# Softmax rows split into two fp16 parts in SBUF before the transposes, and the scores of the unit two ahead issued before them

**Profiler page.** The page is one execution under the profiler, slowest core; times in us unless marked ns, Lnnn a source line. Parts: engine busy times, 40 slices in busy tenths (PEclk is TensorE's granted clock), DMA queues, the critical chain, the costliest instruction groups (busy, mean ns, idle before and its releaser), DMA issues.

```text
span 411.5 us, 13256 instructions
## 1 busy us (share of the span) xinstructions
PE 368.3 (90%) x4541; PEld 281.0 (68%) x4541; DVE 303.6 (74%) x974; ACT 239.2 (58%) x623; POOL 182.5 (44%) x312
## 2 busy tenths in 40 slices
PE   0769989999998999899999989998998999998596
PEld 0346768667776867687677768676766988983366
DVE  7865868878877878687787778877887568818752
ACT  1454676676667666766766676677677620218250
POOL 3724453737363554537363645545387400305110
PEclk9998999999999999999999999999999999999899
DMA  8802130321223040303213130210101050000002
GB/s 242 231 15 54 22 88 19 88 51 54 62 62 88 0 105 18 88 20 85 63 42 76 47 88 0 69 21 12 30 9 25 12 195 2 2 0 2 0 26 78
DMA packets 39307, 22.53 MB, mean 55 GB/s; under 512 B 8176, under 2 KB 39024, under 8 KB 39280
## 3 DMA queue, kind: packets, MB, share of 16 engines
q1 hardware_dynamic: 38464, 21.77, 19.6%
q10 hardware_dynamic: 816, 0.39, 0.3%
HBM read 16.39 MB, written 1.05 MB: 42 GB/s over the span
## 4 chain that ended last, share of the span: by engine, by line
issue 36%; POOL 26%; PE 21%; DVE 9%; ACT 4%; POOLq 1%; DMA 1%; DVEq 0%; ACTq 0%
POOL pr L396 8%; POOL wsp L391 6%; POOL wsc L386 6%; POOL wsp L388 6%; PE ss L1231 5%; PE pj L1231 4%; PE oo L1384 3%; PE pj L1097 2%; DVE ot L1049 1%; PE oo L1162 1%; DMA x_sb<-_attn_hidden_states_dram 1%; DVE tq L986 1%; PE ss L1121 1%; DVE bn L664 1%; PE tp L1085 1%
## 5 line engine op out<-in xcount | busy, mean ns | idle before, releaser
L396 POOL TENSOR_TENSOR pr<-pr,ri 128x208 f32<-128x208 f32 x128 | 68.3, 534 | 149.2 <-DVE ri L761 149.1
L527 ACT ACTIVATE pr<-ssc,mn 128x208 f32<-128x208 f32 x128 | 60.2, 470 | 80.4 <-DVE mn L752 80.4
L1097 PE MATMUL pj<-xT,wsp 128*128 128x512 f16 x384 | 97.0, 390 | 4.2 <-DVE q L742 2.7
L828 DVE TENSOR_TENSOR pt<-tp,pt 128x256 f16<-128x256 f32 x128 | 53.2, 416 | 39.8 <-ACT pt L541 37.2
L1121 PEld LDWEIGHTS ss<-k,q 128*128 128x128 f16 x1152 | 61.2, 98 | 1.5
L1121 PE MATMUL ss<-k,q 128*128 128x128 f16 (+2 forms) x1152 | 61.2, 194 | 0.0
L1097 PEld LDWEIGHTS pj<-xT,wsp 128*128 128x128 f16 x384 | 34.3, 99 | 38.6 <-issue 3.9
L541 ACT ACTIVATE pt<-tp 128x256 f16<-128x256 f32 x128 | 47.7, 372 | 16.7 <-PE tp L1139 16.7
L752 DVE CUSTOM_DVE_ANT_0 ssc<-ss,mask,sc 128x208 f32<-128x208 f32 x128 | 54.2, 424 | 0.0
L1104 PE MATMUL pj<-wsp,xT 128*128 128x128 f16 x768 | 48.2, 219 | 0.2 <-DVE q L742 0.2
L1138 PE MATMUL tp<-identf,pr 128*128 128x128 f32 x128 | 38.2, 299 | 8.9 <-POOL pr L396 8.9
(11 more groups left out here) (169 smaller groups left out, 660.2 us busy)
## 6 DMA issues: line engine op xcount, KB each, us to landing
wo_st<-in_L_attn_Wo_dram SPq DMA_DIRECT2D x1, 2048.0 KB, 10.7
vext<-v SPq DMA_DIRECT2D x32, 64.0 KB, 2.0
wst<-in_L_attn_Wk_dram SPq DMA_DIRECT2D x14, 128.0 KB, 2.3
wst<-in_L_attn_Wq_dram SPq DMA_DIRECT2D x14, 128.0 KB, 2.2
wst<-in_L_attn_Wv_dram SPq DMA_DIRECT2D x14, 128.0 KB, 2.3
vext<-v SPq DMA_DIRECT2D x32, 48.0 KB, 1.9
wmx<-in_L_attn_Wk_dram SPq DMA_DIRECT2D x12, 128.0 KB, 2.3
wmx<-in_L_attn_Wq_dram SPq DMA_DIRECT2D x12, 128.0 KB, 2.2
```

The lines of the kernel that those rows point to most:

```text
L396: nc.gpsimd.tensor_tensor(pr[:, b, 0:KEYS], pr[:, b, 0:KEYS], ri[:, b:b + 1].to_broadcast([P, KEYS]), ALU.mult).then_inc(s_nm, 1)
L527: nc.scalar.activation(pr[:, b, 0:KEYS], ssc[:, b, :], ACT.Exp, bias=mn[:, b:b + 1], scale=-1.0, accum_out=rs[:, b:b + 1]).then_inc(s_ex, 1)
L828: V.tensor_tensor(pt[:, s % 2, 1, :], tp[s % 2][:, 0:2 * P], pt[:, s % 2, 0, :], ALU.subtract).then_inc(s_lo, 1)
L1097: last = mm(pj[:, bank, :], wsp[:, a, lw, m, c, :], xT[:, c, lx, i * 512:(i + 1) * 512], start=n == 0, stop=n == len(passes) - 1)
```

**Starting point.**

| | before |
|---|---|
| time, median of 3 (lowest, highest) | 411.81 us (411.5, 413.93) |
| profiled execution: time, span | 413.29 us, 411.5 us |
| PE busy | 368.3 us, 90% |
| DVE busy | 303.6 us, 74% |
| ACT busy | 239.2 us, 58% |
| POOL busy | 182.5 us, 44% |
| PE busy in 30 to 330 us, by windows of 50 | 47.20, 47.37, 46.96, 47.45, 47.64, 46.13 us |
| granted clock in the same windows | 0.97, then 1.00 in all |
| DVE busy in the same windows | 37.03, 38.63, 39.22, 39.23, 39.15, 38.02 us |
| ACT L541, copy of the transposed rows, 128x256 | 47.7 us, mean 372 ns |
| DVE L752, minimum of the scores | 54.2 us, mean 424 ns |
| POOL L396, normalisation | 68.3 us, mean 534 ns |
| PE L1138, L1139, last transpose's own time | 299, 274 ns |

**Task.**

```python
scores = jnp.einsum('bhqd,bhkd->bhqk', q, k) * SCALING + mask   # |q - k| < 32, or q < 16, or k < 16
attn = jax.nn.softmax(scores.astype(jnp.float32), axis=-1).astype(q.dtype)
out = jnp.einsum('bhqk,bhkd->bhqd', attn, v)
...
x = x + _L0_attn_ref(_layernorm(x, axis=-1), Wq, Wk, Wv, Wo)
x = x + _L0_ffn_ref(_layernorm(x, axis=-1), w1, b1, w2, b2)
```

**Modification.** The normalised row is written by GpSimd as an fp16 high part into a new tile `ph`, and VectorE makes the fp16 low part from the unnormalised fp32 row, the reciprocal and the high part (`plo`). TensorE transposes both parts in fp16, four transposes of 128x128, into the same 1,024 bytes of a PSUM partition that two fp32 ones filled. One ScalarE copy of 512 fp16 columns moves both parts to SBUF, in place of a copy and a subtraction. In TensorE's step the scores of unit s+2 come before the transposes of unit s. In ScalarE's step the copies of projection blocks come before the copy of the transposed rows. In VectorE's step the reciprocal of unit s+1 is followed by the minimum of unit s+2 and then by the low part of unit s+1. `pr` shrinks to 208 columns and is free again once the low part is made.

```diff
-        pr = sb("pr", [P, 2, 2 * P])
+        pr = sb("pr", [P, 2, KEYS])
+        ph = sb("ph", [P, 2, 2, 2 * P], F16)
...
-            def norm(n, b):
+            def norm(n, b, wait=True):
                 pool.wait_ge(s_rc, n + 1)
-                nc.gpsimd.tensor_tensor(pr[:, b, 0:KEYS], pr[:, b, 0:KEYS], ri[:, b:b + 1].to_broadcast([P, KEYS]),
+                if wait:
+                    pool.wait_ge(s_tr, n - 1)
+                nc.gpsimd.tensor_tensor(ph[:, b, 0, 0:KEYS], pr[:, b, :], ri[:, b:b + 1].to_broadcast([P, KEYS]),
                                         ALU.mult).then_inc(s_nm, 1)
...
# ScalarE: exp, and its step
                 if wait:
-                    act.wait_ge(s_tr, n - 1)
+                    act.wait_ge(s_plo, n + 1)
...
-                    act.wait_ge(s_tr, unit(p, a, s) + 1)
-                    act.wait_ge(s_pv, unit(p, a, s) + 1)
-                    nc.scalar.activation(pt[:, s % 2, 0, :], tp[s % 2][:, 0:2 * P], ACT.Copy).then_inc(s_hi, 1)
...
                         blockhi(blk(p, a, i), i % 2 if beside[0] else 1, name, 1 - a, p)
+                    act.wait_ge(s_tr, unit(p, a, s) + 1)
+                    act.wait_ge(s_pv, unit(p, a, s) + 1)
+                    nc.scalar.activation(pt[:, s % 2, :, :].rearrange("p l k -> p (l k)"),
+                                         tp[s % 2][:, 0:2 * P].bitcast(F16), ACT.Copy).then_inc(s_pt, 1)
...
# VectorE
-                dve.wait_ge(s_nm, n)
+                dve.wait_ge(s_plo, n + 1)
                 V.reciprocal(ri[:, b:b + 1], rs[:, b:b + 1]).then_inc(s_rc, 1)
+
+            def plo(p, a, t):
+                n = unit(p, a, t)
+                b = t % 2
+                dve.wait_ge(s_nm, n + 1)
+                V.scalar_tensor_tensor(ph[:, b, 1, 0:KEYS], pr[:, b, :], ri[:, b:b + 1], ph[:, b, 0, 0:KEYS],
+                                       ALU.mult, ALU.subtract).then_inc(s_plo, 1)
...
-                    dve.wait_ge(s_hi, unit(p, a, s) + 1)
...
-                    V.tensor_tensor(pt[:, s % 2, 1, :], tp[s % 2][:, 0:2 * P], pt[:, s % 2, 0, :],
-                                    ALU.subtract).then_inc(s_lo, 1)
...
                         least(*((p, a, s + 2) if s + 2 < ST else (p + a, 1 - a, s + 2 - ST)))
+                    if s + 1 < ST or follows:
+                        plo(*((p, a, s + 1) if s + 1 < ST else (p + a, 1 - a, 0)))
+                    if splits and a == 1 and s == 4:
+                        dve.wait_ge(s_pt, unit(p, a, s) + 3)
+                        chain(0, p + 2, 1, tp[0][0:6, 2 * P:3 * P], None)
...
# TensorE
-                pe.wait_ge(s_nm, n + 2)
-                pe.wait_ge(s_lo, n + 1)
+                pe.wait_ge(s_plo, n + 3)
+                pe.wait_ge(s_pt, n + 1)
...
-                nc.tensor.transpose(tp[t % 2][:, 0:P], pr[:, t % 2, 0:P], identf[:, :])
-                nc.tensor.transpose(tp[t % 2][:, P:2 * P], pr[:, t % 2, P:2 * P], identf[:, :]).then_inc(s_tr, 1)
+                dst = tp[t % 2][:, 0:2 * P].bitcast(F16)
+                for i in range(4):
+                    last = nc.tensor.transpose(dst[:, i * P:(i + 1) * P],
+                                               ph[:, t % 2, i // 2, (i % 2) * P:(i % 2 + 1) * P], identh[:, :])
+                last.then_inc(s_tr, 1)
...
-                pe.wait_ge(s_lo, unit(p, a, t) + 3)
+                pe.wait_ge(s_pt, unit(p, a, t) + 3)
...
                 for s in range(ST):
-                    transposed(p, a, s, scales, follows and a == 1 and not scales)
                     if s + 2 < ST or follows:
...
                         scores(*((a, s + 2) if s + 2 < ST else (1 - a, s + 2 - ST)))
+                    transposed(p, a, s, scales, follows and a == 1 and not scales)
```

More of the change, by code:

```diff
@@ L228, in build @@
         s_tr = sem("s_tr")
-        s_hi = sem("s_hi")
-        s_lo = sem("s_lo")
+        s_plo = sem("s_plo")
+        s_pt = sem("s_pt")
         s_pv = sem("s_pv")
@@ L443, in _ @@
                 split(1, 1, wfirst[:, 1, :, :, :], 0, i)
-            norm(0, 0)
-            norm(1, 1)
+            norm(0, 0, wait=False)
+            norm(1, 1, wait=False)
             with pool.Fori(0, LAST) as p:
@@ L525, in exp @@
                 if wait:
-                    act.wait_ge(s_tr, n - 1)
-                nc.scalar.activation(pr[:, b, 0:KEYS], ssc[:, b, :], ACT.Exp, bias=mn[:, b:b + 1], scale=-1.0,
+                    act.wait_ge(s_plo, n + 1)
+                nc.scalar.activation(pr[:, b, :], ssc[:, b, :], ACT.Exp, bias=mn[:, b:b + 1], scale=-1.0,
                                      accum_out=rs[:, b:b + 1]).then_inc(s_ex, 1)
@@ L589, in _ @@
             act.wait_ge(s_z, 1)
-            nc.scalar.activation(sd[:, 0:1], pr[:, 0, 0:1], ACT.Exp).then_inc(s_warm, 1)
+            nc.scalar.activation(sd[:, 0:1], ph[:, 0, 0, 0:1], ACT.Exp).then_inc(s_warm, 1)
             blockhi(0, 0, FIRST[0], 0)
@@ L650, in _ @@
             V = nc.vector
-            V.memset(rs[:, :], 1.0).then_inc(s_lo, 2)
+            V.memset(rs[:, :], 1.0).then_inc(s_plo, 2)
             V.memset(ri[:, :], 1.0).then_inc(s_pv, 2)
             V.memset(mn[:, :], 0.0).then_inc(s_olo, 2)
-            V.memset(gri[:, :], 1.0).then_inc(s_nm, 1)
+            V.memset(gri[:, :], 1.0).then_inc(s_pt, 2)
             V.memset(grs[:, :], 1.0).then_inc(s_ge, 1)
             V.memset(ones[:, :], 1.0).then_inc(s_sg, 1)
-            V.memset(pr[:, :, :], 0.0).then_inc(s_z, 1)
+            V.memset(ph[:, :, :, :], 0.0).then_inc(s_z, 1)
             V.memset(vext[:, 0, :, :, :], 0.0).then_inc(s_z, 1)
@@ L833, in phase @@
                         least(*((p, a, s + 2) if s + 2 < ST else (p + a, 1 - a, s + 2 - ST)))
+                    if s + 1 < ST or follows:
[3 more added lines that the diff above has]
+                        chain(0, p + 2, 1, tp[0][0:6, 2 * P:3 * P], None)
+                    if splits and a == 1 and s == 7:
+                        dve.wait_ge(s_wlo, (p * 2 + 3) * 3)
+                        dve.wait_ge(s_pt, unit(p, a, s) + 3)
+                        chain(5, p + 2, 1, tp[1][:, 3 * P:3 * P + 12], None)
                     if splits and a == 1 and s in (4, 5):
@@ L877, in phase @@
                     if follows and a == 1 and not splits:
+                        if s in (3, 6):
+                            dve.wait_ge(s_pt, unit(p, a, s) + 3)
                         lastscales(s)
@@ L967, in _ @@
                 chain(i, 1, 1, None, None)
+            plo(0, 0, 0)
             blocklo(None, None, 4, FIRST[4], 0, n=4)
```

**Forecast.** The prediction took TensorE to bound the attention loop, its matmul work unchanged. It summed 411.8 - 8.9 (waits for GpSimd's rows) + 0.9 = 403.8, rounded to 404 us, range 399 to 411.

**Effect.** Slower: a run takes 5.1% more time than it did.

| | before | after |
|---|---|---|
| time, median of 4 (lowest, highest) | 411.71 us (411.5, 413.93) | 433.43 us (432.4, 433.96) |
| ratio, 95% interval | | 1.0512 (1.047 to 1.0554) |
| start of the last unit's score minimum on VectorE | 327.98 us | 347.04 us |
| end of the span | 411.5 us | 431.2 us |

The change made the kernel 5% slower. Of the 19.7 us between the two spans, 19.1 us had gathered when VectorE began the score minimum of the last unit. What comes behind that point takes 83.5 and 84.2 us, so the loss lies in the attention loop.

The account below looks back on a forecast made before the run.

Parts of the forecast that it names:

- TensorE's waits for late rows: TensorE's transposes in the attention loop: the 8.9 us of waits for GpSimd's rows nearly go, little of another 4.3 us.
- the price of the low part: VectorE: a 416 ns subtraction per unit becomes one from SBUF of 458 ns, 5 us more over 128 units.
- off the end-setting path: VectorE's subtraction and ScalarE's copy: their added time does not set the end while they stay under the 2.35 us step.
- the wait inside VectorE's queue: VectorE waits for GpSimd's 534 ns normalisation, largely hidden behind the 424 ns score minimum.
- Four fp16 transposes: TensorE: four fp16 transposes take 0.22 us, as two fp32 ones do.
- ScalarE's copy: ScalarE's copy of the transposed rows grows from 372 ns to about 0.59 us, 28 us more in all.
- The scores ahead of the transposes: TensorE's order: late operands are made one step before the transposes want them, with most of a step of slack.
- The strongest way to the slower side: VectorE's longer queue holds projection banks and fp16 rows back on TensorE, about 0.1 us per unit, 417 us; slower 0.08.

**Why the prediction was wrong.**

The forecast was 404 us, 8 us faster, from this argument: TensorE bounds the loop, the new transposes cost it the same, ScalarE and VectorE have room, and with the scores ahead TensorE's waits for late rows go. The kernel went from 411.71 us to 433.43 us, a ratio of 1.0512 (1.047 to 1.0554).

**The main cause.** The new low part on VectorE reads two operands from SBUF, and in 79 of 128 units it starts 0.08 us after a GpSimd operation on SBUF, as both follow the end of the normalisation. It then lasts until 0.23 us after GpSimd's operation ends: 0.77 to 0.83 us beside the weight splits and 1.62 to 1.79 us beside the 768-column operations of the last two heads, where it takes 0.43 us alone. That is 36.7 us of VectorE's time in all. With the second operand read from PSUM in place of SBUF (zeros, so the subtraction of the high part is left out) and all else kept, all 128 took 411 to 433 ns beside the same GpSimd operations, and the kernel took 412.62 us, 0.9978 (0.995 to 1.0007) of the kernel before. So the conflict between the two engines cost the whole 5%. On GpSimd's side it added 3.7 us, as its splits of one kind went from 614 to 701 ns, and these were gone too. The old subtraction had one operand in PSUM, and its 128 executions took 393 to 426 ns.

**The step that failed first: the price of the low part.** It was put at 458 ns, scaled from an existing operation of the same kind with 256 columns and a mean of 563 ns, so that VectorE gained only 5 us. Measured were 716 ns, and VectorE's busy time rose from 303.6 to 341.0 us. The number taken was itself the mark of the conflict. The view of that line in the kernel before reads (duration ns min/median/max):

```profile
L814 DVE SCALAR_TENSOR_TENSOR wo_sp<-wo_st,wos,wo_sp x7: 467/485/794, 300.2 to 316.7; 128x256 f16<-128x256 f32 x7
```

and its slowest one, at 304.90 us, lay on a GpSimd operation that began at 303.77 us and ended at 305.42 us:

```profile
303.77 1.65 POOL L465 TENSOR_TENSOR wo_sp<-wsc,wo_sp 128x768 f16<-128x768 f32 x1
```

```profile
304.90 0.79 DVE L814 SCALAR_TENSOR_TENSOR wo_sp<-wo_st,wos,wo_sp 128x256 f16<-128x256 f32 x1 [0.20 <-ACT wo_sp L575]
```

It ended at 305.69 us, 0.27 us after GpSimd's did. A mean of 563 beside a median of 485 was the sign; spreading it over 208 columns turned a wait into a rate. The Trainium skill, SBUF — State Buffer, section "Who interferes with whom", says that a VectorE instruction with two SBUF inputs contends with a GpSimd instruction that reads SBUF. The trace agrees, with 1.62 us for two operands in SBUF and 0.43 us for one, each beside a GpSimd operation of 1.47 us.

**The step that failed with it: "off the end-setting path".** VectorE at 77% busy was taken to have room, and the rows were to be ready with most of a step of slack. From 30 to 330 us VectorE was then busy 254.5 us and waiting for the normalisation 31.8 us, together 95% of 300 us. That sum doesn't show by itself that its queue sets the step (in the kernel before, busy time and two waits for ScalarE of 36.0 and 22.4 us made 97%); the run with the low part at 0.43 us does, as 36.7 us less in VectorE's queue, and 3.7 us less in GpSimd's, made the kernel about 21 us shorter. Of the 8.9 us that TensorE waited for late rows nothing was saved; it waited 18.8 us, and 4.7 us more ahead of the transpose of the weight maxima that stands before them in the queue.

**The step that was too small: the wait inside VectorE's queue.** It was called largely hidden behind the score minimum. It was 0.3 us in 107 units. With the low part at 0.43 us and this wait moved to other engines and to the next reciprocal, the kernel took 402.18 us, 0.9738 (0.9674 to 0.9802) of before; with the wait left in, 0.9978. So waiting for the normalisation before the low part costs about 2.5% once the conflict is gone, a little more than the change had been forecast to bring. How much of that is idle time in VectorE's queue, and how much the longer way to the low part, was not separated. The loss itself is not owed to the wait: taking away the conflict alone brought the time back. Whether the wait costs as much while the conflict is there was not tried.

**What held.** Four fp16 transposes cost TensorE what two fp32 ones did: from the first of them to the next matmul the trace has a median of 0.23 us before and after. TensorE was busy 373.7 us against 368.3 us, and 367.7 us in the kernel whose low part reads one operand from SBUF. ScalarE's copy took 594 ns against the 0.59 us that was forecast, 28.4 us more in all, and did no harm: the kernels of 412.62 and 402.18 us have it too (593 and 592 ns). The scores ahead of the transposes helped within the change: with the transposes first the kernel took 439.03 us, a ratio of 1.0623 (1.0562 to 1.0684). In the kernel before, that order alone gave 1.0045 (1.002 to 1.007), although it halved the wait for GpSimd's rows from 8.9 to 4.4 us; its matmuls were busy 4.9 us more, and why stays open. The strongest way to the slower side had been named, rows held back by VectorE's longer queue, but it was given a chance of 0.08 and put down to a long queue and a wait, not to an operation that another engine stretches. Its size, 0.1 us in each unit, was near the 0.1 to 0.2 us of ordinary heads and far from the 0.7 us of units 112 to 119.

**A cure that moved the cost.** Letting GpSimd's weight work wait for the low part took the conflict away (435 ns each) but gave only 1.0315 (1.0248 to 1.0382). The trace offers the reason, which no run tests alone: GpSimd then idled about 0.6 us in each such step, its own chain of normalisation, low part and two splits took 2.3 us, and from 30 to 330 us 43 normalisations started over 0.15 us behind their reciprocals, 20.8 us in all, against 14 and 2.2 us without this cure. With the low part also moved later in VectorE's step it stayed at 1.0295 (1.025 to 1.0341). What a kernel of the reference's arithmetic would gain with neither conflict nor wait was not tried: the kernels of 412.62 and 402.18 us, whose low part reads one operand from SBUF, leave out the subtraction of the high part.

**What to carry to other kernels.**

Before an elementwise step is moved, compare where its operands lie: here a VectorE operation with one operand in PSUM took 0.43 us beside GpSimd, and the same with both in SBUF took 1.62 us beside a GpSimd instruction of 1.47 us. When a price is taken from a row, look at the minimum and the median of that line, not at its mean, and at what the other engine did at the slow ones. And don't call a queue free by its busy share: in the kernel before VectorE was busy 77% of the loop, and 36.7 us more in its queue cost about 21 us.

**What the runs showed of the hardware.**

- A VectorE operation with two SBUF operands that starts 0.08 us after a GpSimd one ends 0.23 us after it, whether GpSimd's takes 0.61, 1.47 or 1.64 us (0.77, 1.62 and 1.79 us in place of 0.43 us). The part after GpSimd's end is less than the 0.43 us that it takes alone.
- GpSimd is held up as well when it comes second: at 171.77 us a split of 0.61 us took 0.75 us, started while a low part was under way.
- With one operand in SBUF and one in PSUM neither was longer for the other: 0.43 us and 1.47 us at the same time.
